# Last stage of an eight-stage transformer block: combined expert weights per batch, stores inside the loop

## What was changed

`mixture_gates` now also finds, for each batch, where the weights of its two chosen experts start in the SBUF tensor `w["all"]` (expert, then q, k, v), and passes on two weights and two places for each batch, each through DRAM. In every step ScalarE loads the four places of a tile into registers and writes the first expert's 128x384 weights, scaled, for each batch (`Wa`); VectorE copies the transposed tile, loads the places as well, and writes the second expert's weights times their factor plus `Wa` (`Wc`). The calls that load the places keep their check of bounds (`min_val`, `max_val`). TensorE projects with `Wc`: 2 matmuls of 64 columns each for q and k, and 4 of 64 columns for v. The statistics of the summed tile are left out in this stage, and SyncE stores x in 16 transfers of 256 KB, each once its four tiles are summed.

```diff
-        xT = sb("xT", [P, RING, NE, P])
+        xT = sb("xT", [P, RING, P])
+            Wa, Wc = sb("weights_first", [P, RING, B2, 3 * P]), sb("weights_both", [P, RING, B2, 3 * P])
+            w_all = w["all"][:, :, :, :].rearrange("p e j n -> p (e j n)")
...
@@ sync
+                for u in range(0, NT, GT):
+                    sp.wait_ge(x_summed, u + GT)
+                    sp.dma_start(out[u * P:(u + GT) * P, :].rearrange("(t p) d -> p t d", p=P), c.x[:, u:u + GT, :]
+                                 ).then_inc(stored, 16)
+                sp.wait_ge(stored, 16 * (NT // GT))
...
@@ tensor, v (i-4)
-                    for e in range(NE):
-                        for b in range(B2):
-                            for h in range(2):
+                    for b in range(B2):
+                        for h in range(2):
...
+                            wv = Wc[:, s, b, 2 * P:3 * P] if moe else w["v"][:, 0, :]
...
@@ tensor, q and k (i-2)
-                        for e in range(NE):
-                            src = ctx_sb[:, s, :] if key == "k" and not moe else xT[:, s, e, :]
-                            mm = pe.matmul(psQKV[:, o:o + P], w[key][:, e, :], src,
+                        wait(pe, wc_made, u + 1)
+                        for o in (0, P):
+                            for b in range(B2):
+                                mm = pe.matmul(psQKV[:, o + S * b:o + S * b + S], Wc[:, s, b, o:o + P],
+                                               xT[:, s, S * b:S * b + S], start=o == 0 and b == 0, stop=True,
+                                               skip_group_check=True)
...
@@ scalar, behind xhat (i)
+                        wait(act, wc_made, u - 3)
+                        _, places = nc.values_load_multi_w_load_instructions(
+                            moe["at"][0:1, u, :], engines=(mybir.EngineType.Activation,), min_val=0,
+                            max_val=3 * 3 * P)
+                        for b in range(B2):
+                            last = act.activation(Wa[:, s, b, :], w_all[:, bass.ds(places[2 * b], 3 * P)], ACT.Copy,
+                                                  scale=moe["two"][:, u, 2 * b:2 * b + 1])
+                        last.then_inc(wa_made, 1)
...
@@ vector, between the maxima and their subtraction (i-1)
-                        dve.tensor_tensor(
-                            xT[:, s].rearrange("p e (b n) -> p e b n", b=B2),
-                            psTY[:, 0:P].rearrange("p (b n) -> p b n", b=B2).unsqueeze(1).broadcast_to([P, NE, B2, S]),
-                            moe["w_rep"][:, u].rearrange("p b e -> p e b").unsqueeze(3).broadcast_to([P, NE, B2, S]),
-                            ALU.mult).then_inc(xT_kept, 1)
+                        dve.tensor_copy(xT[:, s, :], psTY[:, 0:P]).then_inc(xT_kept, 1)
+                        wait(dve, wa_made, u + 1)
+                        _, places = nc.values_load_multi_w_load_instructions(
+                            moe["at"][0:1, u, :], engines=(mybir.EngineType.DVE,), min_val=0,
+                            max_val=3 * 3 * P)
+                        for b in range(B2):
+                            last = dve.scalar_tensor_tensor(
+                                out=Wc[:, s, b, :], in0=w_all[:, bass.ds(places[2 * b + 1], 3 * P)],
+                                scalar=moe["two"][:, u, 2 * b + 1:2 * b + 2], in1=Wa[:, s, b, :],
+                                op0=ALU.mult, op1=ALU.add)
+                        last.then_inc(wc_made, 1)
...
@@ vector (i-7)
-                for u, s in at(i, r, 7):
-                    wait(dve, x_summed, u + 1)
-                    dve.bn_stats(c.stats[:, u, :], c.x[:, u, :]).then_inc(stats_made, 1)
+                if not moe:
+                    for u, s in at(i, r, 7):
+                        wait(dve, x_summed, u + 1)
+                        dve.bn_stats(c.stats[:, u, :], c.x[:, u, :]).then_inc(stats_made, 1)
...
@@ mixture_gates, vector
+            run(dve.tensor_tensor(at[:, :], rank[:, :], place[:, :], ALU.mult))
+            run(dve.tensor_reduce(last[:, :], at[:, :], AX.X, ALU.max))
+            run(dve.tensor_reduce(first[:, :], at[:, :], AX.X, ALU.add))
+            run(dve.tensor_tensor(first[:, :], first[:, :], last[:, :], ALU.subtract))
+            run(dve.tensor_copy(two_at[:, 0:1], first[:, :]))
+            run(dve.tensor_copy(two_at[:, 1:2], last[:, :]))
...
+            for j, where in enumerate((first, last)):
+                run(dve.scalar_tensor_tensor(out=part[:, :], in0=place[:, :], scalar=where[:, 0:1], in1=w[:, :],
+                                             op0=ALU.is_equal, op1=ALU.mult))
+                run(dve.tensor_reduce(two[:, j:j + 1], part[:, :], AX.X, ALU.add))
+            dve.tensor_copy(two[:, :], two[:, :]).then_inc(two_made, 1)
...
@@ mixture_gates, sync: one store and one load of w_rep become two stores and two loads (two, at)
...
@@ program
-        store_x(c, out, sems)
+        if "L3f" not in stages:
+            store_x(c, out, sems)
```

More of the change, by code:

```diff
@@ L271, in attention @@
 def attention(c, name, sems, w, mask=None, key_mask=False, rel=None, scale=1.0, ctxT=None, q_bias=None, k_bias=None,
-              v_bias_col=None, out_bias=None, moe=None):
+              v_bias_col=None, out_bias=None, moe=None, out=None):
     nc, NT = c.nc, c.NT
     DEPTH = 8
-    NE = 4 if moe else 1
     masked = mask is not None
@@ L282, in attention @@
         xhat = sb("xhat", [P, RING, P])
-        xT = sb("xT", [P, RING, NE, P])
+        xT = sb("xT", [P, RING, P])
+        if moe:
+            Wa, Wc = sb("weights_first", [P, RING, B2, 3 * P]), sb("weights_both", [P, RING, B2, 3 * P])
+            wa_made, wc_made, stored = sem("wa_made"), sem("wc_made"), sem("stored")
+            w_all = w["all"][:, :, :, :].rearrange("p e j n -> p (e j n)")
         ctx_sb = None if moe else sb("ctxT", [P, RING, P])
@@ L351, in _ @@
                 sp.wait_ge(mask_filled, 1)
-            if not moe or masked:
+            if not moe:
                 run_steps(sp, NT, DEPTH, RING, step)
+            else:
+                for u in range(0, NT, GT):
[3 more added lines that the diff above has]
+                sp.wait_ge(stored, 16 * (NT // GT))
         @block.gpsimd
@@ L410, in step @@
                         wait(pe, less_made, u)
-                    for e in range(NE):
-                        for b in range(B2):
-                            for h in range(2):
[L414 to L418, removed]
+                    for b in range(B2):
+                        for h in range(2):
+                            o = psQKV[S * h:S * h + S, 256 + S * b:256 + S * b + S]
+                            src = xT[:, s, :] if moe else ctx_sb[:, s, :]
+                            wv = Wc[:, s, b, 2 * P:3 * P] if moe else w["v"][:, 0, :]
+                            mm = pe.matmul(o.rearrange("p (g d) -> p g d", d=DH), src[:, b * S:b * S + S],
+                                           wv.rearrange("k (g h d) -> k g h d", g=8, h=2)[:, :, h, :],
+                                           start=b == 0, stop=True, skip_group_check=True)
                     mm.then_inc(v_done, 1)
@@ L467, in step @@
                         wait(pe, ctx_loaded[s], turns(u, s, 16))
-                    for o, key in ((0, "q"), (P, "k")):
-                        for e in range(NE):
-                            src = ctx_sb[:, s, :] if key == "k" and not moe else xT[:, s, e, :]
-                            mm = pe.matmul(psQKV[:, o:o + P], w[key][:, e, :], src,
-                                           start=o == 0 and e == 0, stop=e == NE - 1, skip_group_check=True)
+                    if moe:
+                        wait(pe, wc_made, u + 1)
[4 more added lines that the diff above has]
+                                               skip_group_check=True)
+                    else:
+                        pe.matmul(psQKV[:, 0:P], w["q"][:, 0, :], xT[:, s, :], start=True, stop=True,
+                                  skip_group_check=True)
+                        mm = pe.matmul(psQKV[:, P:2 * P], w["k"][:, 0, :], ctx_sb[:, s, :], start=False, stop=True,
+                                       skip_group_check=True)
                     mm.then_inc(qk_done, 1)
@@ L526, in step @@
                         wait(act, qk_done, u - 3)
-                        act.activation(xT[:, s, 0, :], psTY[:, 0:P], ACT.Copy).then_inc(xT_kept, 1)
+                        act.activation(xT[:, s, :], psTY[:, 0:P], ACT.Copy).then_inc(xT_kept, 1)
                 for u, s in at(i, r, 5):
@@ L601, in step @@
                     dve.tensor_tensor(c.x[:, u, :], psTY[:, Y:Y + P], c.x[:, u, :], ALU.add).then_inc(x_summed, 1)
-                for u, s in at(i, r, 7):
-                    wait(dve, x_summed, u + 1)
-                    dve.bn_stats(c.stats[:, u, :], c.x[:, u, :]).then_inc(stats_made, 1)
+                if not moe:
+                    for u, s in at(i, r, 7):
+                        wait(dve, x_summed, u + 1)
```

(41 more changed lines are left out.)

## The computation

```python
pooled = hidden_states.mean(axis=1)                    # one row for each batch
logits = jax.nn.relu(pooled @ Wg1 + bg1) @ Wg2 + bg2
vals, idx = jax.lax.top_k(logits, 2)
weights = jnp.zeros_like(logits).at[jnp.arange(B)[:, None], idx].set(jax.nn.softmax(vals, axis=-1))

def moe_proj(W, b):                                    # W is (4, 128, 128)
    Wc = jnp.einsum('be,ecd->bcd', weights, W)
    return jnp.einsum('btc,bcd->btd', hidden_states, Wc) + (weights @ b)[:, None, :]
q, k, v = (moe_proj(W, b).reshape(B, T, 16, 8) for W, b in ((Wq, bq), (Wk, bk), (Wv, bv)))
scores = jnp.einsum('bthd,bshd->bhts', q, k) / np.sqrt(8)
out = jnp.einsum('bhts,bshd->bthd', jax.nn.softmax(scores, axis=-1), v).reshape(B, T, C)
x = x + out @ Wo + bo
```

## The kernel as it stood

| what | value |
|---|---|
| median of three runs | 2499.05 us |
| the profiled execution, its own time | 2498.18 us |
| its span in the profile | 2496.4 us |
| busy in the whole span: PE, DVE, ACT, POOL | 84%, 67%, 54%, 43% |
| busy in the 50 us from 2300 to 2350 us: PE, DVE, ACT, POOL | 50.00, 34.25, 30.25, 13.06 us |
| granted TensorE clock in those 50 us | 1.00 |
| VectorE, subtraction of the maxima, 128x1024 (L585), mean in 2300 to 2340 us | 1215 ns |
| ScalarE, exponential of 128x512 out of PSUM (L532), mean in the same stretch | 598 ns |
| ScalarE, bias and copy of 128x64 out of PSUM (L542), mean in the same stretch | 315 ns |
| VectorE, small operations of the gates on 128x4 and 128x16 | 0.16 to 0.23 us each |
| end of the last operation of the gates; first operation of the pipeline behind them | 2089.48 us; 2092.24 us |
| start of the last addition to x (0.29 us long) | 2478.66 us |

### One profiled run, no edit

The page is one execution under the profiler, slowest core; times in us unless marked ns, Lnnn a source line. Parts: engine busy times, 40 slices in busy tenths (PEclk is TensorE's granted clock), DMA queues, the critical chain, the costliest instruction groups (busy, mean ns, idle before and its releaser), DMA issues. The chain is left out here.

```text
span 2496.4 us, 93571 instructions
## 1 busy us (share of the span) xinstructions
PE 2085.0 (84%) x34195; PEld 1608.2 (64%) x34195; DVE 1665.8 (67%) x3501; ACT 1358.9 (54%) x3666; POOL 1085.0 (43%) x1283
## 2 busy tenths in 40 slices
PE   2999977879999679999899954989957725999996
PEld 1777765557777556777666643867743314888885
DVE  4888837967777589989666624766645563766674
ACT  1777756755555444444344441657747762656553
POOL 3666504643333135555577703717766062222221
PEclk9999958999999889999899955999975557999998
DMA  5211100000000100000011131214434200000002
GB/s 130 51 48 47 39 10 1 0 8 16 14 14 15 34 1 1 0 0 0 15 32 30 28 93 48 85 57 139 143 93 115 79 16 6 2 0 0 0 0 69
DMA packets 174984, 92.44 MB, mean 37 GB/s; under 512 B 68940, under 2 KB 167176, under 8 KB 174856
## 3 DMA queue, kind: packets, MB, share of 16 engines
q1 hardware_dynamic: 157632, 64.40, 9.5%
q0 software_dynamic: 7456, 21.91, 3.1%
q10 hardware_dynamic: 9768, 4.43, 0.8%
HBM read 66.54 MB, written 19.93 MB: 35 GB/s over the span
## 5 line engine op out<-in xcount | busy, mean ns | idle before, releaser
L1260 POOL TENSOR_TENSOR L1f_hl<-L1f_h,L1f_hh 128x512 fp32r<-128x512 f32 x128 | 176.1, 1386 | 195.7 <-DVE L1f_hh L1272 189.6
L1237 ACT ACTIVATE L1f_h<-L1f_H,L1f_w_b 128x512 f32<-128x512 f32 x192 | 132.5, 690 | 150.1 <-PE L1f_H L830 133.3
L377 POOL TENSOR_TENSOR L3f_wide<-L3f_flat,head_of_row 128x512 f32<-128x512 f32 x64 | 66.6, 1040 | 276.1 <-ACT L3f_xhat L559 268.7
L377 POOL TENSOR_TENSOR L1a_wide<-L1a_flat,head_of_row 128x512 f32<-128x512 f32 x64 | 66.6, 1040 | 199.2 <-ACT L1a_flat L552 156.8
L1272 DVE CAST L1f_hh<-L1f_h 128x512 fp32r<-128x512 f32 x192 | 126.4, 671 | 31.1 <-ACT L1f_h L1237 24.2
L569 DVE TENSOR_REDUCE L3f_mx<-L3f_S 128x16 f32<-128x1024 f32 x64 | 78.4, 1225 | 89.6 <-PE L3f_S L445 89.6
L569 DVE TENSOR_REDUCE L1a_mx<-L1a_S 128x16 f32<-128x1024 f32 x64 | 78.4, 1225 | 82.5 <-PE L1a_S L445 82.5
L569 DVE TENSOR_REDUCE L0a_mx<-L0a_S 128x16 f32<-128x1024 f32 x64 | 78.4, 1224 | 42.1 <-PE L0a_S L445 42.1
L377 POOL TENSOR_TENSOR L0a_wide<-L0a_flat,head_of_row 128x512 f32<-128x512 f32 x64 | 66.6, 1040 | 85.4 <-ACT L0a_xhat L559 77.1
L1090 POOL TENSOR_TENSOR L0f_parts<-L0f_parts 128x256 f32<-128x256 f32 x64 | 53.6, 837 | 114.9 <-ACT L0f_parts L1067 114.6
L1545 POOL TENSOR_TENSOR L2f_routed_hl<-L2f_routed_h,L2f_routed_hh 128x512 fp32r<-128x512 f32 x66 | 85.6, 1297 | 30.5 <-ACT L2f_routed_hh L1620 25.9
(11 more groups left out here) (474 smaller groups left out, 7193.4 us busy)
## 6 DMA issues: line engine op xcount, KB each, us to landing
L0a_mask_raw<-mask SPq DMA_DIRECT2D x256, 32.0 KB, 1.8
sorted_x<-L2f_w_zero SPq DMA_DIRECT2D x22, 256.0 KB
L2f_routed_xhat<-sorted_x SPq DMA_DIRECT2D x22, 256.0 KB, 4.1
sorted_y<-L2f_routed_y_out SPq DMA_DIRECT2D x22, 256.0 KB, 4.0
x_all<-x SPq DMA_DIRECT2D x8, 512.0 KB
L0a_ctxT<-ctx_T SPq DMA_DIRECT2D x64, 64.0 KB
L1a_ctxT<-ctx_T SPq DMA_DIRECT2D x64, 64.0 KB
L1a_mask_raw<-mask SPq DMA_DIRECT2D x256, 0.1 KB
```

The source lines that it names most:

```text
L377: pool.tensor_tensor(wide[:, s], flat[:, s, :].rearrange("p (b n) -> p b n", b=B2).unsqueeze(2).broadcast_to([P, B2, 4, S]), c.head_of_row ...
L1237: act.activation(h[:, q % 3, :], psH[:, q % 2, :], ACT.Relu, bias=b1[:, q:q + 1]).then_inc(h_kept, 1)
L1260: pool.tensor_tensor(hl[:, q % 3, :], h[:, q % 3, :], hh[:, q % 3, :], ALU.subtract).then_inc(hl_pool, 1)
```

## A guess before measuring

The loop through the one buffer of scores, no longer TensorE, was to bound the last stage at 5.3 us a step. 2499 - 33 (64 steps) - 12 (end) + 3 (gates) = 2457 us, range 2425 to 2515.

## Measured

The edit cost 1.6% of the run time.

The changed kernel takes 2537.86 us (median of 7 runs, 2532.44 to 2540.52) where the kernel before takes 2498.25 us beside it: a ratio of 1.0159, 95% interval 1.0147 to 1.0170. It is 39.6 us slower. Its profiled span is 2531.4 us, 35.0 us longer than that of before.

What follows compares the result with a forecast made beforehand.

Steps and rivals of the forecast that it cites:

- loads and checks were priced at 0.6 us: Last stage, each step: register loads and bounds checks, priced by no row, partly hidden, leave 0.6 us over.
- the loop through the one buffer of scores: Last stage: maxima, the added operations and subtraction with hand-offs take 4.7 us a step, before loads and checks.
- TensorE no longer bounds the stage, 3.4 to 3.9 us a step: Last stage: smaller q, k and v matmuls leave TensorE 3.4 to 3.9 us a step, against 5.81 us before.
- ScalarE's two operations 0.52 us each, VectorE's 0.55 us each: Last stage, each step: two added 128x384 operations per engine, about 0.52 us each on ScalarE, 0.55 us on VectorE.
- A step of 5.3 us by the loop through the scores: Last stage: the 4.7 us loop plus 0.6 us for loads and checks makes a step of 5.3 us.
- 33 us were forecast: Last stage pipeline: 64 steps, each 0.5 us shorter, save 33 us.
- The queues run ahead, so part of this hides behind the maxima and the exponential: Last stage, each step: queues run ahead of their engines and hide part of loads and checks, leaving 0.6 us.
- 12 us saved at the end: After the loop: 16.6 us from issue to span's end shrinks to the last 256 KB, 4.1 us plus issue.
- 3 us lost at the gates: Gates: some ten small VectorE operations and two more transfers cost 3 us.
- The strongest way to the other side: Last stage: four places cost each engine over 1.3 us uncovered; step 6.4 us, 2528 us; slower by over 0.2%: 0.21.

## Looking back

### Why the prediction was wrong

The main cause: the runtime checks of the four loaded places on ScalarE's queue. Taking away the checks on both engines turned 39.6 us slower into 41.4 us faster (2453.6 us against 2495.0 us for the kernel before). The check on ScalarE alone gave the whole loss (2536.0 us, 43.1 us slower than before). The check on VectorE alone left 36.5 of the 41.4 us of gain (2456.3 us).

The step of the prediction that failed: loads and checks were priced at 0.6 us, a term that stood on no row, and put into the wrong loop. The prediction had the loop through the one buffer of scores as the longest (4.7 us, with 0.6 us on top 5.3 us). The runs showed a circle through ScalarE that takes 5.34 us without any check, and in which ScalarE's checks add about 0.8 us; on top the clock, which the prediction left out, cost 27 us.

- "TensorE no longer bounds the stage, 3.4 to 3.9 us a step": right. q and k took 1.08 us and v 0.45 us in place of 2.12 and 1.15 us, a saving of 1.74 us a step. q and k came out at the upper of the two values given: with half the columns in as many instructions they took as long as one of the two did before (eight weight loads took 0.97 us before and after). v took 0.45 us, not the 0.29 us forecast.
- "ScalarE's two operations 0.52 us each, VectorE's 0.55 us each": they took 0.61 and 0.62 us. This is small.
- "A step of 5.3 us by the loop through the scores": the loop was priced well, 4.66 us from the start of the scores to the end of the subtraction without checks against the 4.7 us forecast, but it is not the bound: the next scores start only 0.71 us later. Without any check, but with the loads, the mean step is 5.34 us, and the pipeline takes 352.9 us (2097.67 to 2450.57 us) against 385.1 us before, a saving of 32.2 us where 33 us were forecast. That this agrees is luck: 0.6 us for loads and checks stood where the longer circle through ScalarE was missing.
- "The queues run ahead, so part of this hides behind the maxima and the exponential": true for the load (0.31 us on ScalarE) and for VectorE's checks, which alone left the mean step at 5.34 us. Not true for ScalarE's. Its queue does not run ahead there, because the operation in front, the second exponential, waits for TensorE: the load starts 0.31 us behind the start of that exponential. From the load's start to `Wa` it is 1.35 us (2330.93 to 2332.28 us: the load, then four checks, one every 0.23 us). The end of the exponential and `xhat` cover 0.66 us of it, and ScalarE stands idle for the other 0.69 us. `Wa` starts 1.17 us behind the start of `xhat`, without the checks 0.39 us. The Trainium skill, "Perfetto Trace Analysis", section "Sequencer Loop", says that engine instructions are pushed into a queue while control instructions are executed by the sequencer itself. The trace agrees: the engine stood idle 0.69 us in front of `Wa` while its queue worked through register operations and asserts.
- What the forecast did not follow: the copy of v stands behind `Wa` on ScalarE, q and k wait for that copy, and the exponential ahead of the checks waits for transposes behind q and k. So what ScalarE's queue leaves uncovered is added to every step: 6.14 us at full clock with the checks, 5.37 us without.
- What the forecast did not price: the clock. TensorE, without a gap before, now idled up to 1.1 us at a time in every step at full clock and was granted 0.85 on average from 2150 to 2450 us. The score matmuls took 0.69 us at 2.4 GHz and 1.16 us at the lower level of 1.2 GHz, and as TensorE's work is part of the circle, the mean step was 6.73 us. Twelve matmuls of no use placed into the wait brought the clock back to 1.00 and took 27 us off, with the mean step at 6.18 us. From there to the kernel without checks (2507.2 to 2453.6 us) it is the other 54 of the 81 us: 6.18 - 5.34 = 0.84 us a step, times 64.
- "12 us saved at the end": the stores alone, put into the kernel before, saved 15.6 us. From the last addition to the end of the span 17.4 us became 2.7 us. The price of 4.1 us for the last 256 KB, from a transfer in another stage, was too high by at least 1.4 us.
- "3 us lost at the gates": 3.8 us by the two traces, near enough.
- The strongest way to the other side was named: loads and checks uncovered for over 1.3 us a step on each engine, a step of 6.4 us, 2528 us. The direction and the cause were right. Its step does not follow from its price: 4.7 + 1.3 us is 6.0 us, and 6.4 us needs 1.7 us. The loss came from less uncovered queue time on one engine (0.77 us), in a longer circle, and the clock on top.

What stays open: why the clock fell with the check on ScalarE and not with none, with TensorE busy 80% and 84% of the steady time. The rows show it and do not explain it.

### What to carry to other kernels

A bounds check on a register value is work for the engine's queue, and it is to be priced as an operation of that engine wherever the queue cannot run ahead, as here behind an operation that waits for another engine. Before work is moved from the bounding engine to two others, follow each of the others around its circle, wait by wait, and not only by its busy time: ScalarE was busy 67% of the steady time here and still set the step. When the profile names a releaser, look in the program whether the engine waits for it at all. And when TensorE stops being the bound, count its clock as a second price: if it idles in every step, look at the granted clock first.

### What the runs showed of the hardware

- A register load of four int32 from SBUF takes 308 ns on ScalarE's queue and 343 ns on VectorE's. The check of one value takes about 0.17 us on ScalarE's and 0.21 us on VectorE's, and one follows another every 0.23 and 0.28 us, so four checks cost more than twice the load.
- The granted clock fell from 1.00 to 0.85 with a gap of TensorE of about a microsecond in each step of 6.1 us, and was 1.00 with gaps of up to 0.9 us in a step of 5.34 us.
- The final 8 transfers of 512 KB took 16.6 us from issue to the end of the span; with 16 transfers of 256 KB inside the pipeline only 2.7 us were left, and the step of 5.81 us did not change.
